# Macaron block on eight cores: a new order of the calls on the four compute engines

**Profiler page.** How to read it: one execution, slowest core, us unless ns; L and a number is a source line. 1 busy time by engine, 2 the same in 40 slices (tenths; PEclk the granted TensorE clock), 3 DMA queues, 4 the chain that set the end, 5 groups by cost and what they waited for, 6 DMA issues and landing times.

```text
span 229.3 us, 3541 instructions; the slowest of 8 cores (223.3 to 229.3 us)
## 1 busy us (share of the span) xinstructions
PE 183.0 (80%) x1113; PEld 145.3 (63%) x1113; DVE 191.9 (84%) x424; ACT 152.0 (66%) x459; POOL 91.5 (40%) x104
## 2 busy tenths in 40 slices
PE   5269679899899899898999564691296999999790
PEld 3256357577767577786888454691285867668580
DVE  3288749798998999999999988999999776856985
ACT  3362568876986798697967759467560246788742
POOL 6600000136587518169849640452405310000991
PEclk9958775999999999999999999798578899999978
DMA  5589400000000000000000000000000000000002
GB/s 149 132 222 324 144 1 3 0 0 0 3 0 3 3 0 0 1 3 0 1 3 0 1 3 0 0 0 0 0 3 0 0 1 0 4 0 0 3 23 69
DMA packets 6650, 6.30 MB, mean 27 GB/s; under 512 B 1066, under 2 KB 6504, under 8 KB 6632
## 3 DMA queue, kind: packets, MB, share of 16 engines
q1 hardware_dynamic: 6520, 6.06, 9.2%
q10 hardware_dynamic: 16, 0.01, 0.0%
q0 software_dynamic: 96, 0.01, 0.0%
HBM read 5.54 MB, written 0.52 MB: 26 GB/s over the span
## 4 chain that ended last, share of the span: by engine, by line
DVE 34%; PE 20%; issue 4%; ACT 3%; DVEq 1%; ACTq 0%
PE bank L246 6%; DVE x L541 5%; PE bank L247 4%; PE bank L248 4%; DVE kvb L803 4%; DVE phi L781 3%; DVE kvc L803 3%; DVE shared L508 2%; PE bank L373 2%; DVE sqa L776 2%; DVE phi L788 2%; DVE hT_hi L487 2%; DVE hT_lo L491 1%; DVE sqa L786 1%; ACT junk L573 1%
## 5 line engine op out<-in xcount | busy, mean ns | idle before, releaser
L573 ACT ACTIVATE junk<-bank 128x256 bf16<-128x256 f32 x96 | 35.9, 383 | 21.1 <-PE bank L338 13.0
L246 PE MATMUL bank<-w_hi,hT_hi 128*128 128x256 f32 x96 | 30.0, 313 | 0.0
L247 PE MATMUL bank<-w_lo,hT_hi 128*128 128x256 f32 x96 | 27.3, 285 | 0.0
L248 PE MATMUL bank<-w_hi,hT_lo 128*128 128x256 f32 x96 | 27.3, 285 | 0.0
L246 PE MATMUL bank<-w_hi,xT_hi 128*128 128x512 f32 x48 | 22.8, 475 | 3.5 <-ACT shared L590 3.5
L266 PE MATMUL bank<-zeros 128*128 128x256 bf16 x160 | 22.9, 307 | 2.4 <-POOL zeros L1120 2.4
L602 ACT ACTIVATE shared<-bank,cols 128x256 f32<-128x256 f32 x48 | 23.8, 566 | 1.2 <-PE bank L373 1.1
L246 PEld LDWEIGHTS bank<-w_hi,hT_hi 128*128 128x128 f32 x96 | 18.5, 193 | 6.1 <-issue 6.1
L626 POOL TENSOR_TENSOR shared<-shared,alpha 128x256 f32<-128x256 f32 x7 | 5.6, 801 | 40.0 <-DVE alpha L531 36.2
L266 PEld LDWEIGHTS bank<-zeros 128*128 128x128 bf16 x160 | 17.0, 110 | 6.1 <-POOL zeros L1120 2.4
L247 PE MATMUL bank<-w_lo,xT_hi 128*128 128x512 f32 x48 | 20.0, 417 | 0.0
(11 more groups left out here) (223 smaller groups left out, 571.0 us busy)
## 6 DMA issues: line engine op xcount, KB each, us to landing
shared<-in_L_ffn_W SPq DMA_DIRECT2D x8, 256.0 KB, 4.9
x<-in_x SPq DMA_DIRECT2D x4, 256.0 KB, 7.0
g2b<-in_L_ffn_g SPq DMA_DIRECT2D x1, 512.0 KB, 7.0
out_x<-x SPq DMA_DIRECT2D x4, 128.0 KB, 1.7
sqa<-in_L_attn_wa SPq DMA_DIRECT2D x1, 256.0 KB, 6.2
sqb<-in_L_attn_wa SPq DMA_DIRECT2D x1, 256.0 KB, 6.5
mag<-in_L_attn_wk SPq DMA_DIRECT2D x1, 256.0 KB, 6.7
phi<-in_L_attn_wv SPq DMA_DIRECT2D x1, 256.0 KB, 6.5
```

What stands on the lines that cost most here:

```text
L246: pe.matmul(out, lh, rh, start=first, stop=False, skip_group_check=True)
L247: pe.matmul(out, lh, rl, start=False, stop=False, skip_group_check=True)
L248: return pe.matmul(out, ll, rh, start=False, stop=last, skip_group_check=True)
L573: act.activation(junk[:, to + e, :], bank[:, e * D:(e + 1) * D], ACT.Square, accum_out=sums[:, e:e + 1]).then_inc(signal, 1)
```

**Timings so far.**

- time, median of 3: 229.88 us
- span of the profiled execution, slowest core: 229.3 us (cores: 223.3 to 229.3)
- PE (TensorE) busy: 183.0 us, 80%
- DVE (VectorE) busy: 191.9 us, 84%
- ACT (ScalarE) busy: 152.0 us, 66%
- POOL (GpSimd) busy: 91.5 us, 40%
- granted TensorE clock of the slowest core: 0.914
- chain that ended last: DVE 34%, PE 20%, issue 4%, ACT 3%

**Reference program.**

```python
x = x + 0.5 * ffn(layernorm(x))
x = x + attn(layernorm(x))
x = x + 0.5 * ffn(layernorm(x))

# ffn: 4 experts, the best 2 of each token by gate score, softmax over the 2
h   = relu(layernorm(xf @ W1[e] + b1[e]) * g1[e] + be1[e])
out = layernorm(h @ W2[e] + b2[e]) * g2[e] + be2[e]
y   = sum(weights * out of the chosen experts) + xf

# attn: a complex linear recurrence along the sequence
q, k, v, a, g = xn @ wq, xn @ wk, xn @ wv, xn @ wa, xn @ wg
a_complex = sigmoid(|a|) * exp(i * angle(a))
s_t = a_t * s_(t-1) + (k * v)_t
out = (q * real(s) * silu(g)) @ wo
```

**Change tried.** Every engine's list is reordered; no call is added or taken away, and each stays on its engine. A few functions get waits that the old order implied. The new functions and the lists, where they differ:

```diff
@@ -484,10 +469,12 @@
         def h_high(dve, r, e):
             dve.wait_ge(S["relu"], r * 8 + 2 * e + 2)
+            after(dve, S["l2"], 4 * (r - 1) + 2 * (e // 2) + 2)
             dve.tensor_copy(hT[0][:, e, :], hT32[:, e, :]).then_inc(S["hhi"], 1)
         def h_low(eng, r, e):
             eng.wait_ge(S["hhi"], r * 4 + e + 1)
+            after(eng, S["l2"], 4 * (r - 1) + 2 * (e // 2) + 2)
             eng.tensor_tensor(hT[1][:, e, :], hT32[:, e, :], hT[0][:, e, :].bitcast(F32), ALU.subtract)\
                .then_inc(low_done[r][e // 2], 1)
@@ -527,6 +514,7 @@
         def mix_weights(dve, r, j, eh=None):
             n, at = ended(r, j, eh), expert_cols(eh)
+            dve.wait_ge(S["route"], (r + 1) * N_ROUTE)
             dve.wait_ge(S["zstd"], 2 * (n + 1))
             dve.tensor_tensor(alpha[r % 2][:, j, at], r_z[:, j, at], wgt[r % 2][:, j, at], ALU.mult).then_inc(S["alpha"], 1)
@@ -558,6 +546,8 @@
         def x_high(act, r):
             act.wait_ge(S["xtr"], r + 1)
+            after(act, S["l1"], 4 * (r - 1))
+            after(act, S["gate"], r - 1)
             act.activation(xT[r % 2][0], px(r)[:], ACT.Copy).then_inc(S["xhi"], 1)
         def weights_copy(act, r):
@@ -654,6 +644,8 @@
             m.then_inc(A["ztr"], 1)
         def project(pe, n, b):
+            pe.wait_ge(aw_ready, len(names))
+            pe.wait_ge(A["zlo"], b + 1)
             for h in range(KT):
                 for k in range(KT):
                     m = exact_product(pe, scan_bank(n, b)[:, h * PT:(h + 1) * PT],
@@ -850,6 +842,9 @@
             act.wait_ge(A["ztr"], b + 1)
             if b == 0:
                 act.wait_ge(cols_ok, 1)
+            if b >= 2:
+                for n in ("ar", "ai", "k", "v"):
+                    act.wait_ge(A["p_" + n], b - 1)
             for k in range(KT):
                 act.activation(zT[b % 2][0][:, k], scan_bank("z", b)[:, k * PT:(k + 1) * PT], ACT.Copy,
...
@@ -1122,17 +1117,17 @@
             pool.dma_start(rows[8:16, :], be1.rearrange("e (k p) -> (e k) p", p=P)).then_inc(rows_loaded, 16)
             pool.dma_start(rows[16:18, :], gamma.rearrange("(k p) -> k p", p=P)).then_inc(rows_loaded, 16)
             split_biases(pool)
+            h_low(pool, 0, 2)
             scan_weights_low(pool, "ar")
-            h_low(pool, 0, 2)
             scan_weights_low(pool, "ai")
+            scan_weights_low(pool, "k")
+            scan_weights_low(pool, "v")
             h_low(pool, 0, 3)
...
             mix_on_pool(pool, 2, 0)
             mix_on_pool(pool, 2, 1)
             mix_on_pool(pool, 3, 0)
+            turn_back(pool, 0)
             norm2(pool, 1)
-            turn_back(pool, 0)
             norm2(pool, 2)
...
@@ -1161,114 +1156,114 @@
         def _(pe):
             warm_setup(pe, 0)
             warm_setup(pe, 1)
+            warm_setup(pe, 2)
+            warm_setup(pe, 3)
             x_transpose(pe, 0)
-            warm_setup(pe, 2)
             gate_scores(pe, 0)
-            warm_setup(pe, 3)
-            warm_setup(pe, 4)
             layer1(pe, 0, 0)
-            rows_transpose(pe)
             layer1(pe, 0, 1)
             x_transpose(pe, 1)
+            warm_setup(pe, 4)
+            rows_transpose(pe)
+            weights_transpose(pe, 0)
             layer1(pe, 0, 2)
             layer1(pe, 0, 3)
-            weights_transpose(pe, 0)
             gate_scores(pe, 1)
             shift(pe, 0)
             h_transpose(pe, 0, 0)
...
+            warm_scan(pe, 0)
+            warm_scan(pe, 1)
+            project_ai(pe, 1)
+            weights_transpose(pe, 3)
+            shift(pe, 3)
             project_k(pe, 1)
-            project_ai(pe, 1)
-            warm_scan(pe, 0)
+            warm_scan(pe, 2)
             z_transpose(pe, 2)
+            project_ai(pe, 2)
+            project_ar(pe, 2)
             project_v(pe, 1)
-            warm_scan(pe, 1)
-            project_ar(pe, 2)
-            project_ai(pe, 2)
+            z_transpose(pe, 3)
             project_v(pe, 2)
-            z_transpose(pe, 3)
+            project_k(pe, 2)
+            warm_scan(pe, 3)
+            project_ai(pe, 3)
             project_q(pe, 2)
-            warm_scan(pe, 2)
+            project_ar(pe, 3)
             project_g(pe, 2)
-            project_ar(pe, 3)
-            project_ai(pe, 3)
-            project_k(pe, 2)
-            project_k(pe, 3)
-            project_g(pe, 3)
-            project_v(pe, 3)
-            warm_scan(pe, 3)
             warm_scan(pe, 4)
             warm_scan(pe, 5)
             warm_scan(pe, 6)
+            project_q(pe, 3)
+            project_k(pe, 3)
+            project_v(pe, 3)
             warm_scan(pe, 7)
-            out_product(pe, 2)
             warm_scan(pe, 8)
             warm_scan(pe, 9)
             warm_scan(pe, 10)
+            project_g(pe, 3)
+            out_product(pe, 2)
             warm_scan(pe, 11)
             warm_scan(pe, 12)
             warm_scan(pe, 13)
             x_transpose(pe, 4)
-            project_q(pe, 3)
             gate_scores(pe, 4)
             layer1(pe, 4, 0)
             layer1(pe, 4, 1)
@@ -1276,32 +1271,32 @@
             weights_transpose(pe, 4)
             layer1(pe, 4, 2)
             layer1(pe, 4, 3)
+            x_transpose(pe, 5)
             shift(pe, 4)
-            x_transpose(pe, 5)
-            warm_second(pe, 0)
             gate_scores(pe, 5)
             h_transpose(pe, 4, 0)
             h_transpose(pe, 4, 1)
             layer1(pe, 5, 0)
             layer1(pe, 5, 1)
             h_transpose(pe, 4, 2)
+            layer2(pe, 4, 0)
             h_transpose(pe, 4, 3)
-            layer2(pe, 4, 0)
-            weights_transpose(pe, 5)
             layer1(pe, 5, 2)
             layer1(pe, 5, 3)
             layer2(pe, 4, 1)
-            layer2(pe, 4, 2)
+            weights_transpose(pe, 5)
             h_transpose(pe, 5, 0)
             h_transpose(pe, 5, 1)
+            layer2(pe, 4, 2)
+            h_transpose(pe, 5, 2)
             layer2(pe, 4, 3)
-            h_transpose(pe, 5, 2)
             h_transpose(pe, 5, 3)
+            shift(pe, 5)
             layer2(pe, 5, 0)
-            shift(pe, 5)
             layer2(pe, 5, 1)
             layer2(pe, 5, 2)
             layer2(pe, 5, 3)
+            warm_second(pe, 0)
...
@@ -1309,123 +1304,123 @@
             act.dma_start(brow[E:2 * E, :], b2).then_inc(brow_loaded, 16)
             act.preload_act_table_set("natural_log_exp_and_others")
             rstd_x(act, 0)
+            x_high(act, 0)
             first_weight_means(act)
-            x_high(act, 0)
             weights_high(act, 0, 0)
+            weights_high(act, 0, 1)
             rstd_x(act, 1)
-            weights_high(act, 0, 1)
             score_exp(act, 0)
-            cols_copy(act)
             squares_a(act, 0, 0)
             squares_a(act, 0, 1)
             norm01(act, 0, 0)
+            weights_high(act, 1, 0)
+            cols_copy(act)
...
@@ -1433,25 +1428,25 @@
             act.preload_act_table_set("sigmoid_and_others")
             arctan(act, 1)
             arctan(act, 2)
+            copy_k(act, 2)
+            squares_ai(act, 3)
             decay(act, 1)
             decay(act, 2)
             act.preload_act_table_set("silu_and_others")
             silu(act, 2)
             sincos(act, 1)
-            copy_k(act, 2)
+            squares_ar(act, 3)
             sincos(act, 2)
-            squares_ar(act, 3)
-            squares_ai(act, 3)
             act.preload_act_table_set("natural_log_exp_and_others")
             magnitude(act, 3)
-            copy_k(act, 3)
             invert(act, 3)
             act.preload_act_table_set("sigmoid_and_others")
+            decay(act, 3)
+            copy_k(act, 3)
             arctan(act, 3)
-            decay(act, 3)
             act.preload_act_table_set("silu_and_others")
+            sincos(act, 3)
             silu(act, 3)
-            sincos(act, 3)
             act.preload_act_table_set("natural_log_exp_and_others")
...
@@ -1478,16 +1473,16 @@
             squares_a(act, 5, 3)
             norm01(act, 5, 1)
             squares_z(act, 4, 1)
-            squares_z(act, 4, 2)
             relu(act, 5, 0)
             relu(act, 5, 1)
+            weights_copy(act, 5)
+            squares_z(act, 4, 2)
             rstd_z(act, 4, 0)
             relu(act, 5, 2)
             relu(act, 5, 3)
             squares_z(act, 4, 3)
-            weights_copy(act, 5)
+            rstd_z(act, 4, 1)
             squares_z(act, 5, 0)
-            rstd_z(act, 4, 1)
             rstd_z(act, 5, 0, 0)
             squares_z(act, 5, 1)
             rstd_z(act, 5, 0, 1)
@@ -1501,155 +1496,155 @@
             stats_x(dve, 0)
             bias_means(dve)
             norm_x(dve, 0)
-            stats_x(dve, 1)
-            split_gate(dve)
             x_low(dve, 0)
             weight_means(dve, 0, 1)
+            split_gate(dve)
+            stats_x(dve, 1)
             scores(dve, 0)
+            compare(dve, 0)
```

(248 more changed lines are left out.)

59 lines of the change are left out of this document (22 added, 37 removed).

**Effect.** The edit saved 0.63% of the run time.

| | before | after |
|---|---|---|
| time, median of 4 | 229.79 us (229.56 to 230.2) | 228.75 us (227.98 to 228.87, and one of 233.91) |
| ratio to before, 95% interval | | 0.9937 (0.9915 to 0.9959) |
| spans of the 8 cores | 223.3 to 229.3 us | 224.9 to 226.2 us |
| VectorE busy | 191.9 us | 177.8 us |
| TensorE busy | 183.0 us | 184.2 us |

The change makes the kernel faster by 0.63%, which is 1.45 us of 229.79 (0.9 to 2.0 us by the interval). One run of after, at 233.91 us, was in a disturbed state and is left out of the ratio. The page of after, the profiled execution on core 1: its first line, busy times, three rows of slices, the chain.

A forecast was written before the change was run, and what follows sets the result against it. VectorE was taken as the limit from 40 to 160 us. From 229.9 us, start -1.8, hand-over +0.7 and tail -1.0 gave 227.8; a better fit in the middle might give one more: 226.9 us, range 223.5 to 230.8.

The forecast's parts named there:

- a better fit in the middle: Middle of the kernel, where VectorE idles 8 us in 120: may give one more us, 227.8 to 226.9 us.
- The start: Kernel start: first product 2 to 3 us earlier, clock taking back up to 2, routing filling VectorE's wait; 1.5 to 2 us gained.
- The reason given first: Start: warm-up groups before the first transpose, x split earlier and low halves sooner bring the first product 2 to 3 us earlier.
- VectorE as the limit from 40 to 160 us: Middle: VectorE busy 88 to 99% of every 20 us with unchanged work, so time moves only where it waits.
- The hand-over from the scan to the second expert layer: Between scan and second expert layer: VectorE idles about 2 us, 1.2 to 1.4 us come back; net 0.7 us lost.
- The loss that was priced: Hand-over: the later cast delays its product to near 172.5, and the addition waits for a cosine; VectorE idles about 2 us.
- The gain: Hand-over: a q projection no longer precedes the gate scores, so 1.23 us of idling goes; 1.2 to 1.4 us back.
- The tail: Kernel end: the last transposes move ahead of one product, closing most of TensorE's 1.41 us gap; 1 us gained.
- The strongest way to slower: Whole kernel: cascading in-order waits, low-clock first product, out product at full 4 to 5 us; about 232 us, slower 0.24.

**Why the sign was right, and the size twice too large.**

The time fell by 0.63% (ratio 0.9937), 1.45 us, where 3.0 us were forecast: 2.1 from waits that were read in the trace, and about one more for a better fit in the middle (227.8 less 1 is 226.8 us; the 226.9 is a slip of 0.1). The main cause is the new order of the first 35 us: alone it makes the kernel 3.4 us faster (227.05 against 230.48 us). Most of that is spent again by one call, a group of zero products for TensorE's clock that the new order moves from the gate scores of the last run to the end of the list: put back, the changed kernel takes 226.13 us, 2.9 us less. In parts, on 230.48 us, it is start -3.4, middle and hand-over -0.2, other calls of the last two runs -0.7, that one call +2.9: -1.4 us. (Each part is the difference of two neighbouring ratios, so they add up to the whole by construction. What is measured is the size of each.) That the total came out on the forecast's side, as a gain, is not owed to the sum alone but in part to luck: the start gained 1.6 us more than was priced, the one call that was not priced cost 2.9, and these two errors have opposite signs.

Point by point:

- **The start, forecast at -1.8 us, was -3.4.** Routing was to fill VectorE's wait for r_a, and that was right: the wait fell from 1.71 to 0.28 us, and it lets TensorE do the transpose of the routing weights early. The size was short, since what was priced were waits at one clock. From 25 to 40 us seven of the eight cores of the old kernel were granted 0.66 to 0.77, the slowest 0.66; in the changed kernel all eight were granted 0.89. The reason given first does not hold: moving the set-up warm-ups (zero products ahead of the first products) was to bring the first product 2 to 3 us forward. It came at 15.2 to 15.9 us on the cores after and at 16.0 to 18.3 before, but at the lower clock (0.63 us for a matmul against 0.39). With the new start and the warm-ups left in their old places it came nearly as soon, at 15.2 to 16.8 us, with a granted clock of 0.70 to 1.00 from 15 to 20 us instead of 0.50 to 0.56, and that kernel is 1.1 us faster than the same one with the warm-ups moved (225.75 us). In the old order the same move, made alone, gained 1.9 us (228.49 against 230.30). What it is worth hangs on the calls around it.
- **VectorE as the limit from 40 to 160 us: wrong.** Its busy time fell by 9.7 us there (112.0 to 102.2) and by 14 us in all, from 191.9 to 177.8 us, with the same operations, and the time did not follow. First the kernel with the new start alone (227.05 us), then the one with the new middle as well (226.88 us): busy us of TensorE, its weight loads, VectorE, ScalarE and GpSimd, then the granted clock.

```profile
40.00:100.00 60.00, 56.99 (x356) 44.49 (x356) 55.75 (x127) 49.34 (x176) 31.98 (x32) 1.00 0.00 1
```

```profile
40.00:100.00 60.00, 58.96 (x368) 45.85 (x369) 47.70 (x125) 52.84 (x181) 32.87 (x34) 1.00 0.00 1
```

  VectorE is busy 8 us less, but by the end of the scan only 2.8 us are gained, and TensorE is busy 57.0 of the 60 us in one and 59.0 in the other. By these rows TensorE is the nearer limit there; in the chain of work that ended last it has 20% before the change and 58% after. Part of VectorE's busy time was waiting within instructions. A comparison of 32 elements a partition lasted 1.30 us beside a subtraction on GpSimd, and the next operation of that size, without one, 0.19 us; in the kernel before, timeline of all engines:

```profile
71.33 1.28 POOL L491 TENSOR_TENSOR hT_lo<-shared,hT_hi 128x512 fp32r<-128x512 f32 x1
71.36 1.30 DVE L444 TENSOR_TENSOR cmp_eq<-sc 128x32 f32<-128x32 f32 x1
...
72.78 0.19 DVE L446 TENSOR_TENSOR cmp_eq<-cmp_eq,lower 128x32 f32<-128x32 f32 x1
```

  The Trainium skill, "SBUF — State Buffer", section "Who interferes with whom", says that a VectorE instruction with two SBUF inputs contends with a GpSimd instruction that reads SBUF, and these two lines agree with that. A busy share near 99% that holds such waits doesn't say that the engine is the limit.
- **The hand-over from the scan to the second expert layer, forecast at +0.7 us net, and the middle, at -1.0, came to -0.2 together.** That this is close to their sum is luck. With the new middle the first normalization of the second layer starts 2.8 us sooner (168.98 against 171.75 us), and the second one only 0.1 us sooner (185.22 against 185.32), so the stretch between them costs 2.7 us. The loss that was priced was there and smaller: VectorE idles 0.90 us for the cosine and 0.22 for the out product, 1.1 instead of 2 us, because that product, from cast to addition, takes 3.6 us at the full clock and not 5.0. The gain was not there: the 1.23 us of idling before the gated q went, and 1.37 us came before VectorE's sum of the gate scores, its next instruction; from x_low to the scores it is 2.63 us before and 2.64 after. What was not priced is TensorE's idling ahead of the transposes of the first of these two runs. Three of the six groups of zero products that stood behind the out product now stand ahead of it. First the kernel before (core 2), then after (core 1):

```profile
167.71 6.17 PE L266 MATMUL bank<-zeros 128*128 128x256 bf16 x48
176.14 1.11 PE L296 MATMUL bank<-ident,xf 128*128 128x128 f32 x4 [2.25 <-DVE xf L420]
```

```profile
163.28 2.79 PE L251 MATMUL bank<-zeros 128*128 128x256 bf16 x24
169.49 0.66 PE L281 MATMUL bank<-ident,xf 128*128 128x128 f32 x4 [3.42 <-DVE xf L405]
```

  TensorE idles 3.42 us there (2.25 before, 1.34 on core 1 before), and the scores and products behind run at the lower clock: 0.59 granted from 170 to 175 us. That the moved zero products are the cause is read from these lines and not shown, as no run puts them back.
- **The tail, forecast at -1.0 us, was -0.7 and then +2.9.** Moving the transposes of the last run ahead of a product, with the other calls of that layer, gains 0.75 us (226.88 to 226.13). The missing term of the sum is the moved group of zero products. The diff shows it, and the sum had no row for it. TensorE idles 1.38 us instead of 0.54, its clock is granted at 0.52 from 190 to 195 us instead of 1.00, and the stretch from the gate scores to the second product grows from 3.66 to 6.7 us. Moved alone in the old kernel it costs 2.4 us (232.90 against 230.48). That is the step that failed.

The strongest way to slower was in-order waits that cascade over four engines, a first product at the low clock, and an out product at its full 4 to 5 us. Of these only the low clock came (0.50 to 0.56 from 15 to 20 us). With the group of zero products in the gap the clock from 185 to 200 us stayed at 1.00 on every core, in the old order and in the new. Without it, it fell on all eight cores of the changed kernel and on six of eight in the old order. The Trainium skill, "TensorE: Matmul & The Clock Gate", section "What's actually happening", has it that the lower level is the default and that activity releases it; these kernels agree, but for the two cores whose clock held through a gap of the same length.

**What to carry to other kernels.**

A reordering is priced by the idle time it leaves on TensorE as well as by the waits it fills: look for every filler call that the diff moves, and read the granted clock of the stretch behind it, before and after. Read busy time with suspicion where VectorE and GpSimd work side by side, and name the limit from waits and from the chain. Where one core sets the time, look at all of them: the fastest core of the old kernel already shows what a stretch costs at the full clock.

**What the runs showed of the hardware.**

- A gap of 1.4 us on TensorE, in a stretch otherwise busy, was followed by a granted clock of 0.77 from 185 to 200 us on all eight cores of one kernel, and of 0.77 to 0.89 on six of eight cores of another; on the other two it stayed at 1.00. With eight zero products, 1.05 us together, in the gap it was 1.00 on all cores of two kernels. The same eight transposes took 1.97 and 1.09 us.
- In one execution of the kernel before, the eight cores were granted 0.66 to 1.00 from 25 to 30 us for the same instructions, and their spans lay between 223.3 and 229.3 us; in the profiled execution after the change they lay within 1.3 us of each other.
- VectorE's comparisons of 32 elements a partition, with two inputs, took 0.18 us alone and up to 1.32 us beside GpSimd, about the length of one GpSimd instruction (1.28 us).
